# ScalarE's shift placed ahead of the copy of r, and batch 2's low sum over the positions made by TensorE

**Profile.** One profiled execution on the slowest core, in us unless ns is written; L12 is line 12 of the kernel. 1 busy time (PEld: TensorE's weight loads), 2 busy tenths in 40 slices (PEclk: granted clock), 3 DMA queues, 4 the chain that ended last, 5 costly groups with the idle time before them and its releaser, 6 DMA issues. The chain is left out here.

```text
span 164.6 us, 3752 instructions
## 1 busy us (share of the span) xinstructions
PE 154.2 (94%) x932; PEld 121.0 (74%) x932; DVE 149.5 (91%) x686; ACT 137.2 (83%) x354; POOL 98.0 (60%) x162
## 2 busy tenths in 40 slices
PE   7998999999999999999999999999999999998820
PEld 7896887777777788887777777888777777785500
DVE  1788999999999999999999999999999999987861
ACT  3685499999999999999999999999999999767351
POOL 3039267776666676667766666766777666541120
PEclk9999999999999999999999999999999999999995
DMA  5999859999999999998999999999999977631136
GB/s 188 403 407 412 313 196 330 324 338 296 350 342 348 346 357 396 345 336 272 380 377 354 336 344 351 358 334 339 329 374 338 377 308 263 255 127 59 75 127 255
DMA packets 14277, 50.84 MB, mean 309 GB/s; under 512 B 1712, under 2 KB 1712, under 8 KB 14256
## 3 DMA queue, kind: packets, MB, share of 16 engines
q1 hardware_dynamic: 13824, 50.08, 83.3%
q10 hardware_dynamic: 432, 0.53, 0.9%
HBM read 33.82 MB, written 16.78 MB: 307 GB/s over the span
## 5 line engine op out<-in xcount | busy, mean ns | idle before, releaser
L751 PE MATMUL o_ps<-x_sb,m_sb 128*128 128x512 f32 x124 | 61.1, 612 | 0.7 <-ACT out_sb L404 0.7
L751 PE MATMUL g_ps<-hl_sb 128*128 128x258 f32 x256 | 47.0, 308 | 0.0
L484 DVE TENSOR_TENSOR hl_sb<-y_sb,hl_sb 128x512 fp32r<-128x512 f32 x64 | 43.7, 687 | 0.0
L574 DVE BATCH_NORM_STATS2 bn<-o_ps 128x6 f32<-128x512 f32 x62 | 40.3, 685 | 1.4 <-PE o_ps L751 1.4
L325 ACT CAST hl_sb<-y_sb 128x512 fp32r<-128x512 f32 x64 | 39.2, 618 | 1.9 <-DMA y_sb<-in_ctx_dram 1.9
L404 ACT ACTIVATE out_sb<-o_ps,shift,gain 128x1024 f32<-128x1024 f32 x31 | 37.4, 1206 | 2.6
L252 POOL TENSOR_TENSOR lsuma<-hl_sb 128x256 f32<-128x256 f32 x30 | 21.9, 729 | 25.9 <-DVE hl_sb L484 25.9
L751 PEld LDWEIGHTS g_ps<-hl_sb 128*128 128x128 f32 x256 | 35.5, 194 | 0.2 <-DVE hl_sb L484 0.2
L263 POOL TENSOR_TENSOR lsumb<-hl_sb 128x256 f32<-128x256 f32 x30 | 21.9, 729 | 17.5 <-DVE hl_sb L484 17.5
L751 PEld LDWEIGHTS o_ps<-x_sb,m_sb 128*128 128x128 f32 x124 | 21.0, 191 | 14.7 <-issue 14.7
L274 POOL TENSOR_TENSOR lsum<-lsuma,lsumb 128x256 f32<-128x256 f32 x30 | 22.3, 743 | 4.2 <-issue 0.4
(11 more groups left out here) (76 smaller groups left out, 288.9 us busy)
## 6 DMA issues: line engine op xcount, KB each, us to landing
y_sb<-in_ctx_dram SPq DMA_DIRECT2D x32, 512.0 KB, 6.3
x_sb<-in_x_dram SPq DMA_DIRECT2D x32, 512.0 KB, 7.1
out_dram<-out_sb SPq DMA_DIRECT2D x31, 512.0 KB, 6.3
w_in<-in_weights_dram ACTq DMA_DIRECT2D x1, 256.0 KB, 5.4
out_dram<-out_sb ACTq DMA_DIRECT2D x1, 256.0 KB, 2.6
out_dram<-out_sb SPq DMA_DIRECT2D x1, 256.0 KB, 2.8
cols<-in_columns_dram ACTq DMA_DIRECT2D x1, 3.0 KB, 3.4
```

Of the source, the lines that this page charges most:

```text
L484: nc.vector.tensor_tensor(hl_sb[:, b % SLOTS, chunks, C:2 * C], y_sb[:, b % SLOTS, chunks, :], hl_sb[:, b % SLOTS, chunks, 0:C].bitcast(F3 ...
L574: nc.vector.bn_stats(bn[:, b % 2, half, :], o_half(b, half)).then_inc(bn_done, 1)
L751: return nc.tensor.matmul(dst, lhsT, rhs, start=start, stop=stop, **more)
```

**Old kernel.**

| what | value |
|---|---|
| median of 3 runs | 166.75 us (166.37 to 167.17) |
| the profiled execution, its own time | 166.47 us |
| its span | 164.6 us |
| busy PE / DVE / ACT / POOL | 94% / 91% / 83% / 60% |
| granted TensorE clock, mean | 0.987 |
| first product of o begins in the first turn, in the second, after the last | 15.42, 19.90, 142.03 us |
| so the first turn, and the mean of the 27 after it | 4.48, 4.523 us |
| the turn of 83.03 to 87.55 us: busy PE, DVE, ACT | 4.52, 4.48, 4.21 us |
| ScalarE in it: normalise, gain, scale of bk begin at | 84.16, 84.47, 84.65 us |
| the eight products of batch 1's low sum (`low_sum(1)`) | 1.00 us, from 10.58 us |

**Computes.**

```python
q = _conv1x1(Wq, bq, y).reshape(B, H, Dh, -1)
k = _conv1x1(Wk, bk, y).reshape(B, H, Dh, -1)
v = _conv1x1(Wv, bv, x).reshape(B, H, Dh, Lx)
scores = jnp.einsum('bhdl,bhel->bhde', q, k) / jnp.sqrt(jnp.float32(E))
attn = jax.nn.softmax(scores, axis=-1)
out = jnp.einsum('bhde,bhel->bhdl', attn, v).reshape(B, E, Lx)
o = _conv1x1(Wo, bo, out) + x
mu = jnp.mean(o, axis=(1, 2), keepdims=True)
var = jnp.var(o, axis=(1, 2), keepdims=True)
o_hat = (o - mu) * jax.lax.rsqrt(var + EPS)
return o_hat * gn_w[None, :, None] + gn_b[None, :, None]
```

**Patch.** In each turn ScalarE writes the shift of batch t - 5 before it copies r of batch t - 3; before, it did so behind that copy, directly ahead of `output`. EARLY goes from 2 to 3, so that batch 2's low sum is made by eight TensorE products into PSUM and added by VectorE, and GpSimd's four additions for batch 2 are gone. The products stand between `transpose_cross(2)` and `statistics(-1)`.

```diff
-EARLY = 2
+EARLY = 3
...
-            fold_second(2)
-            fold_first(2)
-            fold_sum(2)
-            fold_last(2)
             fold_first(3)
             for t in range(4, B + LAGS):
                 inverse_deviation(t - 5)
@@ -429,8 +425,8 @@
                 normalise(t - 3)
                 write_gain(t - 5)
                 scale_bk(t - 2)
+                write_shift(t - 5)
                 copy_r(t - 3)
-                write_shift(t - 5)
                 output(t - 5)
                 copy_cross(t - 1)
                 round_half(t + 1, 0)
@@ -667,6 +663,7 @@
             minimum(1)
             shift_by_pivot(0)
             add_gram(2)
+            copy_high_sum(2)
             invert_sum(1)
 
             for t in range(4, B):
@@ -877,6 +874,7 @@
             value_product(0)
             scores(1)
             transpose_cross(2)
+            low_sum(2, range(0, CH))
             statistics(-1)
```

**After the run.** The edit hardly moved the run time (-0.23%).

| | before | after |
|---|---|---|
| median (22 runs each, same chip) | 166.56 us | 166.25 us |
| ratio of the times, 95% interval | | 0.9977 (0.9968 to 0.9985) |
| the profiled execution, its own time | 166.47 us | 166.27 us |
| its span | 164.6 us | 163.9 us |
| first product of o begins | 15.42 us | 14.84 us |

The kernel is 0.23% faster, 0.4 us by the ratio (0.2 to 0.5) and 0.31 us by the two medians, against the 1.25 us of the forecast.

What follows compares the result with a forecast made beforehand. The prediction took one loop through ScalarE and TensorE to set the turns, with TensorE's own work next. 1.1 us from 27 turns and 0.2 us from the prologue were put together as 1.25: 166.75 - 1.25 = 165.5 us, range 164.8 to 166.8.

Steps and rivals of the forecast that it cites:

- The shift hidden in ScalarE's wait for r: In the turns: the 0.39 us shift fits ScalarE's 0.22 us wait before copying r; output begins some 0.4 us earlier.
- The forecast of 1.1 us for 27 turns: In the turns: 27 turns give back about 0.04 us each, of the 0.4 us each that ScalarE is relieved of.
- the short first turn: The first turn, without an output, took 4.48 us against a later mean of 4.523, showing how little could be gained.
- ScalarE's loop: In the turns: the loop through ScalarE's r copy, shift, output and cross-block copy, then TensorE's products, sets their length.
- The low sum in TensorE's idle time: Prologue: products of about 0.9 us fill TensorE's mostly idle time until near 15.0 us; o's first product begins 0.2 us earlier.
- out of the way: Prologue: with GpSimd out of the way, VectorE's pivot column should be there when the low sum's products end, near 15.0 us.
- Together 1.25 us: Whole kernel: the gains of turns and prologue with an unchanged tail, 166.75 - 1.25 = 165.5 us.
- The tail was called unchanged: Kernel's end, after the turns: the prediction said the tail is unchanged and gave it no term.
- The rival: In the turns: shift doesn't fit, r's copy 0.09 us later, 27 turns lose 0.05 each, 168.1 us; slower by over 0.5%: 0.10.

**Why the prediction was wrong.**

**The main cause.** The change does shorten the turns and the prologue, by about what was forecast, but it also changes how many instructions GpSimd and VectorE are given up to the second turn: 13 fewer on GpSimd (4 additions, 9 waits) and 4 more on VectorE (an operation and 3 waits). Both engines have a few places in their streams at which an operation comes some 0.2 to 0.4 us late though nothing that the profile shows is awaited. The change shifted the operations against these places, and ones that matter came to stand there. The profile after it has two turns longer by 0.35 and 0.41 us, in place of one by 0.22 us, and an operation of VectorE in the tail that is 0.36 us late. The proof is the changed kernel with nothing but empty instructions added on the two engines: its turns have one long one left, by 0.29 us, the late operation of the tail is gone, and it took 0.9939 (0.9919 to 0.9958) of the time before, a gain of 1.0 us, where the change as made gained 0.4 us.

**The shift hidden in ScalarE's wait for r, turns from 4.523 to 4.48 us: right.** The copy of r was not delayed, the output came 0.46 us sooner behind it, and normal turns fell from 4.52 to 4.48 us. With the shift moved alone the kernel took 0.9956 (0.9940 to 0.9972) of the time before. The forecast of 1.1 us for 27 turns was somewhat too large: the mean of 4.523 us that it started from held the old kernel's long turn of 4.74 us and four turns that already took 4.48 us. About 23 turns had 0.04 us to give, 0.85 us. The reason given for the short first turn, that it had no output, was not the right one: the four turns after it had one and were as short. ScalarE's loop became the longest only with batch 4's output, the first that waits for a finished store. With 16 output buffers in place of 4 in the kernel before, that step came at batch 16, and the ratio was 0.9970 (0.9954 to 0.9986).

**The low sum in TensorE's idle time, the first product of o 0.2 us earlier: right at its place, wrong in its sum.** From the transposition of batch 2's cross block to that product it took 1.22 to 1.23 us in place of 1.41 us, in each of the five profiles that have this part. The reason given was half right: GpSimd was not out of the way. VectorE's pivot column, from 13.75 us, took 0.72 us beside an addition of GpSimd for batch 3, and before, from 14.42 us, 0.70 us beside another; after the change the column was ready all the same, at 14.47 us, before the low sum's products ended. But with the low sum moved alone the kernel was slower, 1.0033 (1.0016 to 1.0050).

**The step that failed** is the sum, "Together 1.25 us" (its terms of 1.1 and 0.2 us add up to 1.3): it took the two gains as all that the change does to the time, and put the late operations at nothing, though the old kernel's profile has one, 0.43 us before an addition of GpSimd at 94.82 us with the note "issue". The late operations took back 0.54 us in the turns. The tail was called unchanged; its code is, but VectorE's late operation at 153.52 us came into it, and it took 23.0 us in place of 22.8.

**The rival**, a copy of r that is 0.09 us later in each turn, did not come about: it began at 84.69 us, 0.28 us after the shift, in a turn as short as the others.

**What makes an engine late** was not shown itself. The places go with the count of instructions ahead of them: 13 empty instructions on GpSimd sent its late addition from the turn at 37 us back to that at 91 us, and left VectorE's where it was; 35 on VectorE, which with the change's 4 make up one turn of its stream (39 operations and waits), took its late turn away. The same program had them in the same turns twice, and neither the output's buffers nor the shift moved them. That speaks for the fetching of instructions, and the traces hold a sign of it: they record transfers of the kind "instruction" (13 packets on queue q14 and 8 on q8 in the changed kernel's profile). Behind 153 us, where few other transfers are left, one on q14 begins 0.66 to 0.68 us after the late operation of VectorE in seven of the eight profiles: at 154.20 behind 153.52 us after the change, at 155.15 behind 154.49 us before it. In the eighth, with empty instructions on both engines, that transfer stands at 148.35 us, and no operation just before it is late by more than 0.1 us. Behind the late operations of the turns, of VectorE and of GpSimd, the next transfer on q14 follows after 0.35 to 4.9 us, so for these the tie is not shown. The Trainium skill, Runtime: NRT & Kernel Launch, Instruction fetch mechanics, says that an engine's instruction memory is refilled in blocks of 256 instructions while it runs, and that crossing a boundary costs little that is not hidden. Fixed places agree with that; the cost does not, as one such place took 0.35 us of a turn here. That a refill holds the engine up is argued from where the transfers lie and not shown, and no run here shows the distance of 256 instructions.

**Why the lateness is not absorbed.** GpSimd's 0.34 us cost its turn 0.35 us, and VectorE's 0.22 us cost 0.41 us. VectorE's deviation reads two tensors in SBUF and ended with GpSimd's addition each time the two met (40.86 against 40.84 us, 99.68 against 99.67 us, in the kernel before 95.56 against 95.55 us), in 0.37 to 0.42 us in place of 0.16. The Trainium skill, SBUF — State Buffer, SBUF: two separate sides, says that an operation of VectorE with two inputs in SBUF and one of GpSimd that reads SBUF share a pair of ports, which the one that starts first holds for its whole instruction while the other waits. These traces agree: VectorE's operation with one input in PSUM, which starts at 85.13 us inside GpSimd's addition of 84.94 to 85.67 us, took its usual 0.33 us.

**What to carry to other kernels.**

Where the engines are 90% busy and a turn has hardly anything to spare (here 0.10 us from ScalarE's copy to the load behind it), a change to the prologue isn't local: it moves every later instruction in its engine's stream. List the lengths of all turns, before and after, and look at each odd one; before a loss is put down to the idea, try the same kernel with a few empty instructions on each engine that was late. And a wait already met isn't free: keep it off the loop that sets the turn, or put other work in its shadow.

**What the runs showed that was not expected.**

- A semaphore wait that is long met, ahead of ScalarE's output with 16 output buffers, added 0.06 us between the shift and the output (0.42 to 0.48 us), and 0.04 us to the turn.
- Late operations recur in the same place of a program: the turns from 37.0 and 95.7 us, then 37.2 and 95.9 us.
- The first Gram product took from 1.35 to 2.06 us over eight profiles, and 1.35 and 1.48 us in two profiles of one kernel. Spans that differ by under half a microsecond should be compared from a point behind it.
